# Routing and leaf trees of a fast-feedforward layer put into one stage, chunk by chunk

### What does this kernel compute?

```python
def _fff(x, node_w, node_b, w1, b1, w2, b2):
    cur = zeros(N)
    for _ in range(DEPTH):                       # DEPTH = 4
        score = einsum('nd,nd->n', xf, node_w[cur]) + node_b[cur]
        cur = 2 * cur + 1 + (score >= 0)
    sel = one_hot(cur - N_NODES, N_LEAVES)       # 16 leaves
    hidden_all = relu(einsum('nd,ldh->lnh', xf, w1) + b1[:, None, :])
    hidden = hidden_all * sel.T[:, :, None]
    return einsum('lnh,lho->no', hidden, w2) + sel @ b2
q, k, v = (_fff(x, *weights[i]) for i in 'qkv')  # x: after the first attention, normalised
attn = softmax(einsum('bqd,bkd->bqk', q, k) * scale)
out = einsum('bqk,bkd->bqd', attn, v)
```

### What does the change do?

The two stages become one. The loop over tiles goes chunk by chunk, and within a chunk over q, k and v (24 tiles). The routing of chunk 0 runs alone at the start; that of chunk c + 1 is spread over the tiles of chunk c, its parts put ahead of fixed tiles. The normalisation takes one chunk at a time and not two. The matmul banks of the hidden tiles go from 5 to 3, since routing holds two. The weights of all three trees are split into high and low parts at the start and held; x is held in two parts of two chunks. The raw weights are loaded in the last three steps of the head attention. At the start of the stage the small biases are loaded ahead of the last batch's denominators. The turned values of a chunk are made a little later behind its outputs.

```diff
+PROJECT_AT, ADD_AT, REFINE_AT, TURN_AT, NODES_AT, COMPARE_AT, SELECT_AT = 1, 2, 4, 7, 10, 11, 15
...
+def load_weights(sp, g, ins, f):
+    nm = "qkv"[f]
+    sp.dma_start(g["w1"][:, f, :].rearrange("d (l h) -> d l h", l=LEAVES), ins[f"L0_ffn_{nm}_w1"].rearrange("l d h -> d l h")).then_inc(g["w_loaded"][f], 16)
+    sp.dma_start(g["w2"][:, f, :, :], ins[f"L0_ffn_{nm}_w2"].rearrange("(m l) h o -> (l h) m o", l=2)).then_inc(g["w_loaded"][f], 16)
...
+                if n >= NG - FF:
+                    load_weights(sp, g, ins, n - NG + FF)
...
-def add_projected(nc, m, g, hand, gather, ins):
...
+def route_trees(nc, m, g, hand, gather, ins):
...
+    norm = Norm(m, g["x"])
...
-    att = gather.att
...
+    NH, NT_, NM, NP = 4, 3, 3, 3
...
+    def where(n):
+        return n // PER, n // HID % FF, n % HID
...
-            def load_weights(f):
...
+            def load_chosen(d):
+                if d >= NM:
+                    sp.wait_ge(hid_ready, (d - NM + 1) * HALF_HID)
+                k, f, i = d // (2 * FF), d // 2 % FF, d % 2 * HALF_HID
+                if d % (2 * FF) == 0:
+                    store_sel(k)
+                    sp.wait_ge(sel_stored[k], 16)
+                for side in range(2):
+                    src = bass.AP(g["sel_dram"].tensor, (f * LEAVES + 2 * i + side) * (B * T) + k * CH, [[0, LW], [2 * B * T, HALF_HID], [1, CH]])
+                    sp.dma_start(chosen[d % NM][side * LW:(side + 1) * LW, :, :], src).then_inc(chosen_loaded[d % NM], 16)
 
             hand.wait_heads(sp, B - 1)
-            gather.load_den(sp, B - 1)
-            gather.load_num(sp, B - 1)
-            load_weights(0)
-            gather.store_inverse(sp, B - 1)
             sp.wait_ge(b2_cleared, 1)
             for i, name in enumerate("qkv"):
                 for r in (i * LEAVES, SELROW + i * LEAVES):
                     sp.dma_start(b2f[r:r + LEAVES, i, :], ins[f"L0_ffn_{name}_b2"]).then_inc(b2_loaded, 16)
-            gather.load_inverse(sp, B - 1)
-            load_weights(1)
-            load_weights(2)
             with nc.allow_non_contiguous_dma(reason="columns of biases, once"):
                 for f, nm in enumerate("qkv"):
                     sp.dma_start(g["b1"][:, f, :], ins[f"L0_ffn_{nm}_b1"].rearrange("(m l) h -> (l h) m", l=2)).then_inc(columns_loaded, 16)
                 for i, name in enumerate(["L1_ffn_mu_r", "L1_ffn_mu_k"]):
                     sp.dma_start(g["mu"][:, i:i + 1], ins[name].rearrange("(d o) -> d o", o=1)).then_inc(columns_loaded, 16)
-            for c in range(NCH):
-                store_sel(c)
+            gather.load_den(sp, B - 1)
+            gather.load_num(sp, B - 1)
+            load_chosen(0)
+            load_chosen(1)
+            gather.store_inverse(sp, B - 1)
+            load_chosen(2)
+            gather.load_inverse(sp, B - 1)
+            for d in range(3, 2 * FF * NCH):
+                load_chosen(d)
 
         @block.gpsimd
...
-            pool.memset(b2f[:, :, :], 0.0).then_inc(b2_cleared, 1)
-            for c in range(CAUSAL_TAIL, AHEAD):
-                divide(c)
-            for k in range(NCH):
-                if k + AHEAD < NCH:
-                    divide(k + AHEAD)
-                low_part(k)
-                if k == 4:
-                    split_second_bias()
-                if k in (5, 6):
-                    split_weights(k - 5)
+            pool.memset(b2f, 0.0).then_inc(b2_cleared, 1)
+            divide(0)
+            split_weights(0, 0)
+            split_weights(0, 1)
+            low_part(0)
+            split_second_bias()
+            divide(1)
+            for f in range(1, FF):
+                for k in range(2):
+                    split_weights(f, k)
+            for c in range(1, NCH):
+                low_part(c)
+                if c + 1 < NCH:
+                    divide(c + 1)
...
             add(0)
-            add(1)
+            norm.refine(dve, 0)
             gather.reciprocal(dve, B - 1)
             dve.wait_ge(limit_ready, 1)
-            for j in range(NCH // 2 + 1):
-                if 2 * j < NCH:
-                    norm.refine(dve, j)
-                for c in (2 * j + 2, 2 * j + 3):
-                    if c < NCH:
+            compare(0)
+            descend(0)
+            dve.wait_ge(columns_loaded, 16 * (FF + 2))
+            for n in range(TILES + 1):
+                c, at = n // PER + 1, n % PER
+                if c < NCH:
+                    if at == ADD_AT:
                         add(c)
-                for c in (2 * j - 2, 2 * j - 1):
-                    if c >= 0:
-                        route(c)
+                    if at == REFINE_AT:
+                        norm.refine(dve, c)
+                    if at == COMPARE_AT:
+                        compare(c)
+                    if at == COMPARE_AT + 1:
+                        descend(c)
+                if n < TILES:
+                    choose(n)
+                if n >= 1:
+                    low(n - 1)
...
             act.activation(limit[:, :], g["node_b"][:, :], ACT.Copy, scale=-1.0).then_inc(limit_ready, 1)
             norm.take_root(act, 0)
             hand.wait_heads(act, B - 1)
-            for j in range(NCH // 2 + 1):
-                if 2 * j < NCH:
-                    norm.apply(act, 2 * j)
-                    norm.apply(act, 2 * j + 1)
-                    turned(2 * j)
-                    turned(2 * j + 1)
-                if 2 * j + 2 < NCH:
-                    norm.take_root(act, j + 1)
-                if j >= 1:
-                    selected(2 * j - 2)
-                    selected(2 * j - 1)
+            norm.apply(act, 0)
+            turned(0)
+            selected(0)
+            for n in range(TILES):
+                c, at = n // PER + 1, n % PER
+                if c < NCH:
+                    if at == ADD_AT + 1:
+                        norm.take_root(act, c)
+                    if at == REFINE_AT + 1:
+                        norm.apply(act, c)
+                    if at == TURN_AT + 1:
+                        turned(c)
+                    if at == SELECT_AT + 1:
+                        selected(c)
+                act.wait_ge(hid_ready, n + 1)
+                if n >= NH:
+                    act.wait_ge(used, n - NH + 1)
+                act.activation(hid_hi[n % NH][:, :], hid[n % NT_], ACT.Relu).then_inc(hi_ready, 1)
+                o, i = n // HID - 1, n % HID
+                if o >= 0 and i == LAG + 1:
+                    take(o)
+                if o >= 1 and (o - 1) % FF == FF - 1 and i == 1:
+                    keep((o - 1) // FF)
+            take(NCH * FF - 1)
+            keep(NCH - 1)
...
+            project(0)
+            turn(0)
+            nodes(0)
+            select(0)
             for n in range(TILES + LAG):
                 if n < TILES:
                     hidden(n)
                 if n >= LAG:
                     output(n - LAG)
-                c, i = n // HID - 1, n % HID
-                if c >= (FF - 1) * NCH and i == LAG + 2:
-                    turn(c % NCH)
...
+                o, i = n // HID - 1, n % HID
+                if o >= 0 and o % FF == FF - 1 and i == HID - 1 and n < TILES:
+                    turn_values(o // FF)
+                c, at = n // PER + 1, n % PER
+                if c < NCH:
+                    if at == PROJECT_AT:
+                        project(c)
+                    if at == TURN_AT:
+                        turn(c)
+                    if at == NODES_AT:
+                        nodes(c)
+                    if at == SELECT_AT:
+                        select(c)
+            turn_values(NCH - 1)
...
                 phase("open", project_heads, g["w_a"], hand, ins)
-                phase("heads1", attend_causal, hand, gather)
-            with ExitStack() as two:
-                m2 = Mem(nc, two, "two")
-                g["x_hi"], g["x_lo"] = m2.sb("x_hi", [P, B * T], F32R), m2.sb("x_lo", [P, B * T], F32R)
-                g["wp"] = [[m2.sb(f"w{k + 1}{part}", [P, LEAVES * LW], F32R) for part in ("hi", "lo")] for k in range(2)]
-                phase("route", add_projected, hand, gather, ins)
-                phase("trees", trees)
+                phase("heads1", attend_causal, hand, gather, ins)
+            phase("trees", route_trees, hand, gather, ins)
```

More of the change, by code:

```diff
@@ L1235, in add_projected @@
     limit = m.sb("limit", [P, NN])
-    bits = m.sb("bits", [P, 2, TPC, NN, 2], BF16)
+    bits = m.sb("bits", [P, TPC, NN, 2], BF16)
     way = [m.sb(f"way{d}", [P, TPC * TREES, 2 ** (d + 1)], BF16) for d in range(1, DEPTH - 1)]
[L1238 to L1242, removed]
@@ L1243, in add_projected @@
-    psN = [m.ps(f"psN{u}", [P, TPC, NN]) for u in range(2)]
-    psL = [m.ps(f"psL{u}", [P, CH], BF16) for u in range(2)]
+    sel = m.sb("sel", [P, TPC, SELROW], BF16)
+    x_hi, x_lo = m.sb("x_hi", [P, 2, CH], F32R), m.sb("x_lo", [P, 2, CH], F32R)
```

(123 more changed lines are left out.)

175 lines of the change are left out of this document (31 added, 144 removed).

### What did one profiled run look like?

The page is one execution under the profiler, slowest core; times in us unless marked ns, Lnnn a source line. Parts: engine busy times, 40 slices in busy tenths (PEclk is TensorE's granted clock), DMA queues, the critical chain, the costliest instruction groups (busy, mean ns, idle before and its releaser), DMA issues. The chain is left out here.

```text
span 1753.6 us, 47457 instructions
## 1 busy us (share of the span) xinstructions
PE 1591.0 (91%) x18938; PEld 1013.2 (58%) x18938; DVE 1464.1 (83%) x2104; ACT 1256.7 (72%) x2519; POOL 799.6 (46%) x1472
## 2 busy tenths in 40 slices
PE   5699999898966999999899669999999999999977
PEld 3366666665655887877688324444444444444446
DVE  7698889888766999998677679999999999999923
ACT  7487788787833444454566558888988889888855
POOL 6488888888845001000331333444444444444434
PEclk9699999999975999999999869999999999999989
DMA  7522232323173855565000262111121121112131
GB/s 251 211 87 88 86 96 90 96 87 99 52 149 46 97 95 91 93 88 76 0 1 1 98 227 65 55 54 59 54 71 54 54 73 51 59 56 66 32 78 48
DMA packets 119828, 141.86 MB, mean 81 GB/s; under 512 B 22205, under 2 KB 80698, under 8 KB 119610
## 3 DMA queue, kind: packets, MB, share of 16 engines
q1 hardware_dynamic: 119178, 138.78, 31.0%
q10 hardware_dynamic: 432, 0.07, 0.0%
HBM read 92.70 MB, written 44.98 MB: 79 GB/s over the span
## 5 line engine op out<-in xcount | busy, mean ns | idle before, releaser
L956 DVE TENSOR_REDUCE heads_mx<-heads_psM 128x1 f32<-128x1024 f32 x512 | 602.5, 1220 | 39.7 <-PE heads_psM L1052 23.6
L1031 ACT ACTIVATE heads_probs<-heads_psS 128x512 f32<-128x512 f32 x1024 | 546.4, 600 | 74.9 <-PE heads_psS L1075 69.0
L649 DVE TENSOR_REDUCE heads_mx<-heads_psM 128x1 f32<-128x1024 f32 (+7 forms) x512 | 356.7, 752 | 60.1 <-PE heads_psM L782 46.8
L735 ACT ACTIVATE heads_probs<-heads_psS 128x512 f32<-128x512 f32 x576 | 310.3, 603 | 85.7 <-PE heads_psS L747 78.3
L692 POOL TENSOR_TENSOR heads_probs<-heads_probs,one_ebias 128x512 f32<-128x512 f32 (+2 forms) x320 | 314.9, 1001 | 63.3 <-ACT heads_probs L735 56.7
L996 POOL TENSOR_TENSOR heads_masked<-heads_probs,g_tri 128x128 f32<-128x128 f32 x512 | 226.9, 459 | 225.6 <-ACT heads_probs L1031 225.6
L1052 PE MATMUL heads_psM<-three_kS,three_qS 48*128 48x512 bf16 x1024 | 229.5, 393 | 10.5 <-DVE heads_mx L956 6.7
L1075 PE MATMUL heads_psS<-three_qS,three_kS 50*128 50x512 bf16 x1024 | 236.9, 388 | 0.3 <-ACT heads_probs L1031 0.3
L1605 ACT ACTIVATE trees_hid_hi<-trees_hid 128x512 fp32r<-128x512 f32 x192 | 121.7, 634 | 152.1 <-DVE trees_hid L1626 151.3
L808 PE MATMUL heads_psS<-one_qS,one_kS 50*128 50x512 bf16 (+3 forms) x768 | 152.2, 338 | 30.1 <-DMA one_qS<-heads_mrow 28.7
L1626 DVE SCALAR_TENSOR_TENSOR trees_hid<-trees_psH,g_b,trees_chosen 128x512 f32<-128x512 f32 x192 | 143.9, 750 | 30.9 <-DMA trees_chosen<-leaf_choice 13.1
(11 more groups left out here) (276 smaller groups left out, 3156.5 us busy)
## 6 DMA issues: line engine op xcount, KB each, us to landing
trees_chosen<-leaf_choice SPq DMA_DIRECT2D x96, 256.0 KB, 7.0
head_outputs<-g_small SPq DMA_DIRECT2D x128, 128.0 KB
one_qS<-q_parts SPq DMA_DIRECT2D x128, 96.0 KB
one_kS<-k_parts SPq DMA_DIRECT2D x128, 96.0 KB
three_qS<-q_parts SPq DMA_DIRECT2D x128, 96.0 KB
three_kS<-k_parts SPq DMA_DIRECT2D x128, 96.0 KB
q_parts<-g_w SPq DMA_DIRECT2D x8, 768.0 KB, 4.2
k_parts<-g_w SPq DMA_DIRECT2D x8, 768.0 KB, 6.0
```

Of the source, the lines that this page charges most:

```text
L649: last = dve.tensor_reduce(mx[:, p, qb:qb + 1], psM[(n * NM + i) % 2][:, at:at + w], AXX, ALU.max, negate=True)
L735: act.activation(probs[n % 2][:, slot * CH:(slot + 1) * CH], ring.bank(i)[:, :], ACT.Exp).then_inc(slot_taken, 1)
L956: dve.tensor_reduce(mx[:, n % 2, k:k + 1], psM[k % 2][:, :], AXX, ALU.max, negate=True).then_inc(max_taken, 1)
L1031: act.activation(probs[n % 2][:, kb, h * CH:(h + 1) * CH], ring.bank(i)[:, :], ACT.Exp).then_inc(slot_taken, 1)
```

### How fast was the old version?

| what | value |
|---|---|
| median of three runs | 1751.8 us (1747.13 to 1755.4) |
| profiled execution | 1755.32 us, span 1753.6 us |
| TensorE busy over the span | 1591.0 us, 91% |
| VectorE busy | 1464.1 us, 83% |
| ScalarE busy | 1256.7 us, 72% |
| GpSimd busy | 799.6 us, 46% |

### What was predicted before the run?

TensorE was taken as the tree stage's limit with VectorE close, both nearly full in the new loop. About 30 us gained at the start and 29 us given back in the loop were to give 1749 us, between 1734 and 1766 us.

### Faster or slower?

The kernel needs nearly the same time, 0.26% less.

The changed kernel takes 1745.07 us (median of 20 runs, 1740.58 to 1750.1) against 1748.69 us (20 runs of the kernel before). The ratio is 0.9974, with a 95% interval of 0.9964 to 0.9984: faster by about 0.3%, a small gain that is clear of the scatter. The profiled execution has a span of 1747.7 us, 5.9 us under the one before.

What follows compares the result with a forecast made beforehand.

Steps and rivals of the forecast that it cites:

- hardly any change: Whole kernel: 1749 us predicted, with a chance of 0.37 for a time within 0.5% of before.
- 30 us gained: Start of the tree stage: only chunk 0's routing stands ahead, so the first choice comes at 530 us, not 559.71 us.
- 29 us given back: Loop over tiles: routing inside it makes each chunk 4.2 us longer, seven times, about 29 us.
- the request for the last batch's denominators: Before the first tile: asked for at 495.53 us before, expected near 510 us, behind weights' transfers and small biases.
- the first load of chosen rows: Way to the first tile: this load was said to have taken 11.68 us, counted towards the 530 us.
- 33.6 us a chunk before: Old loop: TensorE's tiles for one chunk, 24 at 1.40 us each, taken as its length.
- 37.8 us after: New loop: expected length of a chunk with routing, both engines nearly full and three banks between them.
- VectorE at about 37 us: New loop, per chunk: 5.3 us of routing and 24 tiles at 1.28 us make 36 us, plus some slowing by GpSimd.
- TensorE at 36.6 us: New loop, per chunk: 33.6 us of tiles and an estimated 3 us of routing.
- three banks between them: New loop: with three banks between two nearly full engines, a chunk was expected to take 37.8 us.
- The way to a slower time: Loop: late chosen rows and three banks not covering VectorE's routing make chunks 40 us, about 1767 us; slower overall: chance 0.27.

### Why was the prediction right in its time, and which steps of it were off?

The forecast was hardly any change, from 1751.8 to 1749 us, and the kernel went from 1748.69 to 1745.07 us. The main cause of so small an outcome is an exchange: the first tile starts 35.4 us sooner after the attention, and the loop over the tiles is 28.1 us longer, since the routing of seven chunks now stands in it. With all of that routing left out and the rest kept, a chunk fell from 38.85 to 34.55 us, about that of the old loop, and the kernel took 1716.08 us, 0.9806 of the time before. So the give-back is the routing, and neither three banks nor the new order costs time without it.

That the forecast change of -2.8 us lies so close to the measured -3.6 us is in part luck. Its own terms, 30 us gained and 29 us given back, make 1750.8 us and not 1749; and the start came out 4.5 us better than forecast. Nor do the stretches add up to the medians' difference exactly: the two profiled executions differ by 5.9 us.

- **The start.** The forecast put the first tile at 530 us for 559.71 us before, 30 us sooner. It came at 525.22 us, 34.5 us sooner on the same scale. Of the 4.8 us by which it beat the forecast, 3.0 are the request for the last batch's denominators, which went out at 507.02 us and not at 510, and 1.8 are the way from there to the first tile. For that way the forecast put 11.68 us down to the first load of chosen rows. That was a misreading: 11.68 us is VectorE's idle time before the first tile, which holds the choice's trip to DRAM as well; the load itself, from its issue at 550.69 us to the tile, took 9.0 us.
- **A part that the sum left out.** The weights loaded in the attention's last steps delay those steps. From the copy of its fifth last head to that of its last they took 18.7 us before, 19.9 us in the changed kernel's profile, and 18.7 us again with the loads put back to the start of the stage. In the profiles of five altered kernels that kept the early loads they took 21.3 to 22.1 us, but there the first tile followed the last copy sooner. From the fifth last copy to the first tile all six took 56.2 to 57.4 us, against 60.5 us with the loads put back and 91.4 us before. So in the profiled pair the delay takes 1.2 us from the start's gain (34.2 us, counted from the fifth last copy), and the loads still pay: put back, they made the kernel 0.35% slower than before, at 1755.51 us.
- **The loop.** 33.6 us a chunk before and 37.8 us after were forecast, 7 x 4.2 = 29 us. Measured are 34.6 us before, on average over the first 168 tiles, and 38.85 us after. Both were about 1 us too small. The 33.6 us came from a count of matmuls in one window of 30 us; tiles went at 34.0 us per 24 even there, and the turning of values and GpSimd's splitting of weights add the rest elsewhere. The two errors are alike and cancel: the difference, 4.24 us a chunk, makes 29.7 us in seven chunks, and the last chunk with the end of the trees is 1.6 us shorter than before, which gives the 28.1 us.
- **What sets a chunk.** The forecast had VectorE at about 37 us, with a slowing by GpSimd, and TensorE at 36.6 us, both nearly full. The traces show about 36 us of work on VectorE (32.2 us with the routing left out), with 0.9 us from two low parts (the `low` operations) that GpSimd's work stretches, and 34.55 + 2.7 = 37.2 us on TensorE, an estimate. So two engines do lie close together; the 37.8 us above both were laid to three banks between them, which no run tested. With about 1.5 us of VectorE's operations left out a chunk took 38.38 us; with 1.34 us of TensorE's left out 38.86 us; with the wait for the own chunk's stored rows taken away 38.27 us; with that wait and TensorE's 1.34 us both taken away 37.86 us. None of these alone brings more than 0.6 us of the 4.3 us that the routing costs. The round trip on top of VectorE's work is shown as a limit, by the 0.58 us that a chunk is shorter without it. Below that only the trace speaks: at 37.9 us VectorE is at work for about 36.3 us, and TensorE's matmuls wait for nothing but VectorE's low parts. That VectorE's work sets the chunk there is argued, not shown.
- **The way to a slower time.** The late arrival of the chosen rows was named with 40 us a chunk. It did come, as waits of 3.83 to 0.54 us at the starts of the chunks, 11.0 us in all, but taking them away won back only 0.58 us a chunk, 4.1 us in all, as VectorE's work and its other waits stay.

The round trip is the part of a chunk that varies. In the loop a store of 48 KB took 1.70 to 4.82 us from its issue until the load that waited for it was issued. The Trainium skill, "DMA: Bandwidth & Descriptors", section "Latency and other measured facts", gives a fixed cost of about 2 us to a transfer and lays most of it to the memory's access time, which grows with load. By that figure a store and a load in a row cost about 4 us, an estimate, ahead of the time for their bytes. The trace agrees in size for a store with no load under way ahead of it (1.61 us for the first chunk's). In the loop each store ended 0.2 to 1.6 us after the load issued ahead of it had landed, so the spread follows that load; and the loads behind it took about 9 us to the tile that needed them.

### What carries over to other kernels?

Work that is moved from in front of a loop into a loop whose engines are over 90% busy isn't hidden: count what it adds to each engine and set the sum against what the start gains, here 28 us against 35 us. When several limits lie within a few per cent of each other, taking work from the busiest engine can show nothing (1.34 us a chunk gave 0.0 us here), and an experiment has to relax two at once, or all. A place in an in-order engine's program is part of a chain's latency: here 3.6 of 17.6 us went by until TensorE reached the turning of a choice that was ready.

### What did the runs show of the hardware that was not expected?

- An engine that is 98% busy need not be the limit: without about 9.4 us of TensorE's work the loop was as long, and TensorE was busy for 227.37 of 240 us instead of 234.21.
- With the weights' loads put back to the start of the stage, VectorE's operations stretched to GpSimd's: a low part of 128 x 512 took 2.21 us in place of 0.68 us and an operation on four columns 2.21 us in place of 0.16 us, while GpSimd split weights in operations of 2.72 and 2.36 us. The Trainium skill, "SBUF — State Buffer", section "Who interferes with whom", says that VectorE shares its second pair of ports with GpSimd, and that a VectorE instruction with two inputs in SBUF contends with a GpSimd instruction that reads SBUF. The trace agrees: both operations have two such inputs, and each ended within 0.6 us of the GpSimd operation that it met (537.58 and 537.04 us; 540.94 and 540.93 us). In the changed kernel's loop two low parts of a chunk are stretched in this way, to 1.13 and 1.11 us.
- The same first attention, with the same program, ended its last copy at times from 482.69 to 490.11 us in six profiles with early loads, while the stretch from its fifth last copy to the first tile varied by 1.2 us (56.2 to 57.4 us). So spans of single profiles can't be compared to a few microseconds; stretches counted from an event inside come closer.
